# At most two loads under way on the load queue of a streaming matmul, add and GELU

**Trace summary.** How to read it: one execution, slowest core, us unless ns; L and a number is a source line. 1 busy time by engine, 2 the same in 40 slices (tenths; PEclk the granted TensorE clock), 3 DMA queues, 4 the chain that set the end, 5 groups by cost and what they waited for, 6 DMA issues and landing times.

```text
span 202.3 us, 1196 instructions; the slowest of 8 cores (200.5 to 202.3 us)
## 1 busy us (share of the span) xinstructions
PE 128.3 (63%) x256; PEld 39.4 (19%) x256; DVE 88.5 (44%) x128; ACT 68.3 (34%) x65; POOL 0.2 (0%) x4
## 2 busy tenths in 40 slices
PE   0759999999999999999999999999100000000000
PEld 0223223232322222222222222223000000000000
DVE  0126676666666666767676767676200000000000
ACT  0040254545454646454545555595300000000000
POOL 0000000000000000000000000000000000000000
PEclk9988999999999999999999999999955555555555
DMA  5999999999999999999999999999999999999995
GB/s 142 251 318 362 330 356 327 313 335 326 317 335 343 303 279 328 355 323 362 333 345 340 384 392 348 350 357 345 355 350 357 345 349 352 347 362 343 352 369 214
DMA packets 6918, 67.24 MB, mean 332 GB/s; under 512 B 768, under 2 KB 768, under 8 KB 1792
## 3 DMA queue, kind: packets, MB, share of 16 engines
q1 hardware_dynamic: 6048, 64.03, 94.2%
q10 hardware_dynamic: 864, 3.15, 3.8%
HBM read 33.62 MB, written 33.55 MB: 332 GB/s over the span
## 4 chain that ended last, share of the span: by engine, by line
PE 62%; DMA 5%; issue 3%; ACT 1%; DVE 0%; SPq 0%; DVEq 0%; ACTq 0%
PE products L152 58%; DMA places<-x 5%; PE parked L152 4%; ACT places L176 1%; DVE places L163 0%; SPq L129 0%; DVEq L161 0%; ACTq L174 0%
## 5 line engine op out<-in xcount | busy, mean ns | idle before, releaser
L152 PE MATMUL products<-places,weights_head 128*128 128x512 f32 x240 | 117.3, 611 | 5.2
L163 DVE TENSOR_TENSOR places<-products,places 128x512 f32<-128x512 f32 x120 | 82.9, 691 | 39.6 <-PE products L152 39.6
L176 ACT ACTIVATE places<-places 128x1024 f32<-128x1024 f32 x60 | 63.3, 1057 | 65.1 <-DVE places L163 65.1
L152 PEld LDWEIGHTS products<-places,weights_head 128*128 128x128 f32 x240 | 35.7, 188 | 86.8 <-issue 86.8
L152 PE MATMUL parked<-places,weights_head 128*128 128x512 f32 x12 | 7.3, 761 | 2.5 <-DMA places<-x 2.4
L152 PE MATMUL products<-weights_head 128*128 128x512 f32 x4 | 3.7, 1080 | 6.4 <-DMA weights_head<-wc_head 6.4
L163 DVE TENSOR_TENSOR parked<-parked,places 128x512 f32<-128x512 f32 x6 | 4.2, 699 | 5.6 <-PE parked L152 5.6
L163 DVE TENSOR_TENSOR weights_head<-products,weights_head 128x512 f32<-128x512 f32 x2 | 1.4, 691 | 9.5 <-PE products L152 9.5
L176 ACT ACT_TABLE_LOAD x1 | 1.3, 1283 | 11.0 <-DVE weights_head L163 11.0
L152 PEld LDWEIGHTS parked<-places,weights_head 128*128 128x128 f32 x12 | 2.5, 230 | 8.0 <-issue 8.0
L176 ACT ACTIVATE places<-parked 128x1024 f32<-128x1024 f32 x3 | 2.8, 1015 | 0.0
## 6 DMA issues: line engine op xcount, KB each, us to landing
places<-x SPq DMA_DIRECT2D x21, 1536.0 KB, 50.1
out<-places SPq DMA_DIRECT2D x19, 1536.0 KB, 46.4
out<-places ACTq DMA_DIRECT2D x6, 512.0 KB, 22.9
weights_head<-wc_head SPq DMA_DIRECT2D x1, 576.0 KB, 5.2
out<-weights_head SPq DMA_DIRECT2D x1, 512.0 KB, 45.5
```

The lines of the kernel that those rows point to most:

```text
L152: nc.tensor.matmul(product(u, n, first), weights, cells(u, first, BANK), start=True, stop=True).then_inc(product_ready, 1)
L163: nc.vector.tensor_tensor(total, product(u, n, first), cells(u, first, BANK), ADD).then_inc(sum_ready, 1)
L176: nc.scalar.activation(result(u, first, PIECE), source, GELU).then_inc(gelu_ready, 1)
```

**Starting point.**

| what | value |
|---|---|
| time, median of 3 runs | 204.24 us (204.13 to 204.44) |
| profiled execution: its own time | 203.83 us |
| its span on the slowest core | 202.3 us (cores: 200.5 to 202.3) |
| PE busy | 128.3 us (63%) |
| VectorE, ScalarE busy | 88.5 us (44%), 68.3 us (34%) |
| HBM read and written | 33.62 MB and 33.55 MB, 332 GB/s over the span |
| SyncE's queue, share of the 16 DMA engines | 94.2% |
| ScalarE's queue, share of the 16 DMA engines | 3.8% |
| load of a unit, issue to landing, median | 50.1 us |
| store of a unit, issue to landing, median | 46.4 us |
| store of a piece by ScalarE, issue to landing, median | 22.9 us |

**Computes.**

```python
xr = jnp.transpose(x, (0, 2, 3, 1)).reshape(B, H, W, 4, 128)
out = jnp.einsum('bhwij,ijk->bhwik', xr, wc)
out = out.reshape(B, H, W, C).transpose(0, 3, 1, 2)
return jax.nn.gelu(x + out, approximate=False)
```

**Change tried.** The load of unit u is issued only once the load of unit u-2 has landed with all its sixteen parts. For unit 1 that is the load of the head; unit 0 is issued without a wait, as before. Places, queues, the order of issue and the rest of the kernel stay.

```diff
+AHEAD = 2
@@ block.sync
             def load(u):
+                if u >= AHEAD - 1:
+                    sp.wait_ge(loaded[u - AHEAD], DMA)
                 sp.dma_start(cells(u, 0, WIDE), in_dram(u)).then_inc(loaded[u], DMA)
```

**Effect.** The edit hardly moved the run time (+0.43%).

| | before | after |
|---|---|---|
| time, median of 20 runs each | 204.47 us (203.34 to 205.61) | 205.56 us (204.11 to 206.83) |
| ratio | | 1.0043, 95% interval 1.0025 to 1.0061 |
| profiled execution, its own time | 203.83 us | 204.76 us |
| its span, slowest core | 202.3 us | 203.2 us |
| mean span of its eight cores | 201.5 us | 202.4 us |

The change makes the kernel slower by 0.43%, about 0.9 us by the ratio. Executions of this program fall into a faster and a slower state, and all times here are of the faster one.

The account below looks back on a forecast made before the run. The prediction took the DMA transfers to bound the kernel: 67 MB at 332 GB/s is the span's 202 us. It added about 0.4 us to 204.24 us and forecast 204.6 us, range 203.4 to 207.5.

Parts of the forecast that it names:

- The path: Whole kernel: transfers bound it, 67 MB at 332 GB/s is the span's 202 us; the change alters no byte, queue or order.
- The cover: Load stream: when a load lands, the next holds about 4.8 us of work against 2 to 3 us to restart; slowest engine never dry.
- far enough ahead to idle: Load stream: a DMA engine ahead of the slowest by more than some 2 us idles, but it idled at the end before.
- The loss: DMA engines: a loss comes only where engines change roles, put at 0 to 1 us, about 0.4 us in the sum.
- The rival of the prediction: Load stretch: equalised engines stop disturbing each other, 312 GB/s moves towards 352; one per cent more gives 203.2 us; chance faster 0.2.

**Why the prediction was right, and where its reason was not.**

**The path.** That the transfers bound the kernel, and that no byte and no order of them changes, held. TensorE waited for no load after unit 0, as forecast, and the last load went out at 108.5 us (forecast: near 100 us), when enough finished units were there to keep the queue full: from 160 to 180 us core 0 moved 350 GB/s, before 352. The Trainium skill, "HBM Reference", section "Specifications (TRN2)", gives about 358 GB/s for a core when both cores of a memory stream; the 350 to 352 GB/s of this stretch come within about 2% of it, and the load stretch stays below with 327 to 333.

**The cover.** The prediction set 4.8 us of work in the other load against 2 to 3 us for a landing, the wait and the next start. With one load under way the engines stood idle 2.2 us for each load, at a time of 242.87 us for 205.36 us; so a second whole load covers it. With two half loads, whose cover is only about the gap, the engines stood idle 19.2 us and the time was 230.74 us for 207.98 us of halves without waits. With whole loads they stood idle 0.8 and 1.0 us in two traces of the change, and 0.8 us before. The step held: the engines don't run dry. Nor did an engine get far enough ahead to idle, as the prediction had allowed for: the sixteen parts of a load landed on average 1.4 to 1.7 us apart, less than the some 2 us from which on the prediction had an engine idle.

**The loss.** The prediction put 0.4 us on engines that change roles and run dry in turn; the time was 0.43% longer, about 0.9 us (interval 0.25 to 0.61%), and 0.62%, about 1.3 us (0.41 to 0.84%), when the same change was timed again on another occasion. This is the term that failed, in its mechanism and, by a factor of two to three, in its size. The idle time it rests on isn't there, so that the sum pointed to the slower side was in this part luck. What is there: **with two loads under way the load stream is about 2% slower from 80 us on, while the engines stay busy.** From 80 to 110 us the cores moved 333.9 GB/s after and 341.3 before; in six traces it is 332.1 to 333.9 with two loads under way in that stretch, and 338.4 to 341.3 with three or without a limit there. The DMA share is 1.00 in all of them (means of eight cores). 2% of 30 us is 0.6 us. From 60 to 80 us, with the same two loads under way, the rate was 320.8 to 321.6 GB/s against 316.5 to 319.6, and nothing was lost.

**What is shown, and what isn't.** Shown is that the depth is the cause: with three loads under way the ratio was 1.0004 (0.9985 to 1.0024), although SyncE had nearly as many waits and turned to the stores at 104.5 us. Neither the waits, nor the late stores, nor the late second load cost the time; with the waits kept only up to unit 10 (of the units 0 to 20, one load each) the ratio was 1.0005 (0.9984 to 1.0026). With the waits only from unit 11 on it was 1.0024 (0.9996 to 1.0052), which alone would not be clear. Seen in the records of the packets is that a 12 KB row takes longer: from 80 to 110 us a mean of 585 to 590 ns in the three traces with two loads under way and 575 to 580 ns in the other three. The middle row takes 460 to 462 ns in all six; the long ones grew (one in ten took over 902 to 909 ns, where it had been 863 to 872 ns).

Why these rows take longer, and why only from 80 us on, stays open. The parts of a load land closer together with two under way (1.4 to 1.7 us for 2.2 to 2.6 us), and one could think that sixteen engines in step disturb each other more in the memory. The same traces speak against this, if not strongly: the parts of units 11 and 12, which land between 73 and 80 us, are closer together too (1.6 to 1.9 us for 2.1 to 2.4 us), and there is no loss from 60 to 80 us. The spread was never changed by itself.

Nor is the whole loss placed for certain. Besides the 0.6 us there is the stretch behind the last load's landing: 86.1 us in the three traces with two loads under way at the end, 85.7 to 85.9 us in the other three, because less had been stored by then (29.9 MB were left to store against 29.7 to 29.8 MB, at an equal rate of 352 GB/s). As an estimate the two make up about the 0.9 us. When the last load lands can't confirm it: that was at 115.7 us before and 116.3 us after, but at 117.0 and 116.9 us in the traces of three loads under way and of the waits up to unit 10, which lost no time. One trace of each kernel scatters by more than the effect.

**The rival of the prediction.** It had equalised engines disturbing each other less, and a faster load stretch, 203.2 us. The engines did become more equal (parts 1.7 us apart for 2.3 us), and the load stretch became slower, so its sign was wrong.

**What to carry to other kernels.**

When a load stream fills the DMA engines, price a limit on its depth by two numbers: the work in the transfers that remain when one lands, and the gap from that landing to the next data, here 2.2 us for an average engine. A cover equal to the gap cost 11% of the time here, a cover of twice the gap about 0.5%, though without idle engines, and four times the gap nothing that could be measured. A DMA share of 1.00 doesn't prove that the rate is unharmed, so compare GB/s over the same stretch on all cores, and then in shorter ones: here the loss stood in the last 30 us of the loads alone.

**What the runs showed of the hardware.**

- SyncE's queue took about ten transfers of 1.5 MB (nine to eleven had not landed when the next was accepted) and then made SyncE wait: before, eleven loads were issued by 15.5 us and the other ten by 71.9 us. That is where its 50.1 us from issue to landing came from; they were not needed, as three loads under way did as well.
- Packets speed up when others rest: 0.55 us for a 12 KB row with one load under way, 0.60 us with many, means over all loads. So idle engine time isn't all lost: 45 us more of it moved the last load by 36.9 us.
- The same bytes in rows of 6 KB for 12 KB, in twice as many loads, without any wait, took 1.27% longer (1.09 to 1.44%), and the parts of a load landed 5.1 us apart for 2.3 us.
- ScalarE's 512 KB stores, in rows of 4 KB on a second queue, landed after 22.9 us beside loads in 12 KB rows and after 15.5 us beside loads in 6 KB rows, as if the two queues took turns by rows and not by bytes; this was not tested by itself.
